# Cross attention in a decoder layer: maxima turned and subtracted in float32, the order of the projections, and slots six iterations behind

## What was changed

The maxima stay float32: they go into a buffer of 32 columns whose last 16 are zero, are transposed as float32, and are the weights of a float32 product with a constant of -1s and 0s, where two bf16 parts and a bf16 constant stood before. On TensorE the query and value projections, the count and the gate come between the scores and the subtraction, and the transpose of a group's rows (`turn2`) behind it. On ScalarE the exponential comes first in the iteration. On all engines a group's steps are one or two iterations earlier, the slots six behind the last tile and not eight.

```diff
-    k[:, K_NEG:K_NEG + H] = -1.0 * (P_[:, None] % H == np.arange(H)[None, :])
+    k[:, K_NEG:K_NEG + H] = -1.0 * (P_[:, None] % 32 == np.arange(H)[None, :])
...
-        mx2 = sb("mx2", [128, 2, H])
-        mparts = sb("mparts", [128, 2, 2 * H], BF16)
-        mT = sb("mT", [128, 2, 2 * H], BF16)
-        negE = sb("negE", [128, H], BF16)
+        mx2 = sb("mx2", [128, 2, 32])
+        mT = sb("mT", [128, 2, 32])
...
             for k in range(NT + 6):                       # ScalarE
-                for m in behind(k, 4):
-                    norm2_start(m)
+                if k < NT:
+                    exp2(k)
                 for c in due(k, 0):
                     if c + 1 < NC:
                         q_copy(c + 1, 0)
                 for c in due(k, 1):
                     if c + 1 < NC:
                         q_copy(c + 1, 1)
-                for c in due(k, 3):
+                for c in due(k, 2):
                     if c < 2:
                         v_copy(NC + 2 + c, P6)
-                if k < NT:
-                    exp2(k)
                 for m in behind(k, 4):
+                    x2T_copy(m)
+                for m in behind(k, 5):
+                    gate_exp_step(m)
+                for m in behind(k, 3):
+                    norm2_start(m)
                     apply2(m)
-                for m in behind(k, 5):
-                    x2T_copy(m)
-                for m in behind(k, 6):
-                    gate_exp_step(m)
...
                         ins = pe.matmul(PS2[t % 2][ps, r, :], mT[ps, t % 2, :],
-                                        negE[ps, r * J:(r + 1) * J, None].to_broadcast([32, J, B]), start=False, stop=True,
+                                        cst[ps, K_NEG + r * J:K_NEG + (r + 1) * J, None].to_broadcast([32, J, B]), start=False, stop=True,
...
-            for k in range(NT + 8):                       # TensorE
+            for k in range(NT + 6):
                 if k < NT:
                     scores2(k)
+                for m in behind(k, 6):
+                    count(m)
+                for m in behind(k, 5):
+                    gate(m)
                 for c in due(k, 0):
                     if c + 1 < NC:
                         project_q(c + 1, 0)
-                for m in behind(k, 3):
-                    project_out2(m)
-                if 2 <= k <= NT + 1:
-                    values2(k - 2)
-                for m in behind(k, 5):
-                    turn2(m)
-                for m in behind(k, 8):
-                    count(m)
-                for m in behind(k, 6):
-                    gate(m)
-                if k < NT:
-                    subtract(k)
                 for c in due(k, 1):
                     if c + 1 < NC:
                         project_q(c + 1, 1)
...
+                for m in behind(k, 3):
+                    project_out2(m)
+                if 2 <= k <= NT + 1:
+                    values2(k - 2)
+                if k < NT:
+                    subtract(k)
+                for m in behind(k, 4):
+                    turn2(m)
...
-                    dve.tensor_copy(negE[:, :], cst[:, K_NEG:K_NEG + H]).then_inc(ones_ready, 1)
+                    dve.memset(mx2[:, :, H:32], 0.0).then_inc(ones_ready, 1)
...
-                link(dve.tensor_reduce(mx2[:, b, :], scores_of(t), AX.X, ALU.max))
-                link(dve.tensor_copy(mparts[:, b, 0:H], mx2[:, b, :]))
-                link(dve.tensor_tensor(mparts[:, b, H:2 * H], mx2[:, b, :], mparts[:, b, 0:H], ALU.subtract))
+                link(dve.tensor_reduce(mx2[:, b, 0:H], scores_of(t), AX.X, ALU.max))
                 if t >= 2:
                     dve.wait_ge(pe_sub, t - 1)
-                dve.transpose(mT[:, b, :], mparts[:, b, :]).then_inc(max_ready, 1)
+                dve.transpose(mT[:, b, :], mx2[:, b, :]).then_inc(max_ready, 1)
...
-            for k in range(NT + 8):                       # VectorE
+            for k in range(NT + 6):
                 if k < NT:
                     maxima(k)
+                for m in behind(k, 6):
+                    route_c(m)
+                for m in behind(k, 5):
+                    route_a(m)
                 if 1 <= k <= NT:
                     turn_probs(k - 1)
...
                 for m in behind(k, 3):
                     moments2(m)
-                for m in behind(k, 4):
+                for m in behind(k, 5):
+                    route_b(m)
+                for m in behind(k, 3):
                     dve.wait_ge(r02, m + 1)
                     newton(NT + GROUPS[m][0], NT + sum(GROUPS[m])).then_inc(shift2, 1)
-                for m in behind(k, 8):
-                    route_c(m)
-                for m in behind(k, 6):
-                    route_a(m)
-                for m in behind(k, 7):
-                    route_b(m)
```

## The computation

```python
q = _rotate(q, sin_q, cos_q)                    # 16 heads, d = 8
k = _rotate(k, sin_k, cos_k)
att = jnp.einsum('bhqd,bhkd->bhqk', q, k) / jnp.sqrt(D)
att = jnp.where(mask, att, -1e9)
att = jax.nn.softmax(att, axis=-1)
y = jnp.einsum('bhqk,bhkd->bhqd', att, v)
... = y.transpose(0, 2, 1, 3).reshape(B, Tq, C) @ W_c
x = _layernorm(x + ...)
# then the experts
scores = jax.nn.softmax(xf @ w_gate, axis=-1)
weights, idx = jax.lax.top_k(scores, 2)
oh = jax.nn.one_hot(idx.reshape(-1), 8)
pos = (jnp.cumsum(oh, axis=0) * oh).sum(-1) - 1   # the slot of a token in its expert
exp_x = exp_x.at[flat_e, pos_c].add(xf[tok] * vmask)
```

## Where the time went without the edit

| | before |
|---|---|
| time, median of 3 | 309.17 us (306.87 to 311.57) |
| profiled execution | 311.98 us |
| its span | 310.2 us |
| PE busy | 184.6 us (60%) |
| DVE busy | 173.7 us (56%) |
| ACT busy | 111.5 us (36%) |
| POOL busy | 125.1 us (40%) |
| POOL scatters (L285), x32 | 31.5 us, 984 ns each |
| DVE maxima (L1201), x16 | 19.6 us, 1222 ns each |

### Its profile

How to read it: one execution, slowest core, us unless ns; L and a number is a source line. 1 busy time by engine, 2 the same in 40 slices (tenths; PEclk the granted TensorE clock), 3 DMA queues, 4 the chain that set the end, 5 groups by cost and what they waited for, 6 DMA issues and landing times.

```text
span 310.2 us, 6744 instructions
## 1 busy us (share of the span) xinstructions
PE 184.6 (60%) x2677; PEld 108.1 (35%) x2677; DVE 173.7 (56%) x510; ACT 111.5 (36%) x232; POOL 125.1 (40%) x120
## 2 busy tenths in 40 slices
PE   2966968865967788884649352430069999640000
PEld 1523754544413344441334232430035654430000
DVE  6987998674445889899826922772003131110284
ACT  2997135347023234532402221300035463440035
POOL 9299841760004023040540063077501756576240
PEclk9975879997587999998857855555569999995555
DMA  7273113998225131230112011011170101011813
GB/s 207 64 240 78 37 45 85 179 191 255 68 65 203 38 69 28 63 69 4 34 38 70 2 34 36 1 43 51 38 267 2 51 34 44 34 52 48 241 48 119
DMA packets 30624, 25.39 MB, mean 82 GB/s; under 512 B 3969, under 2 KB 26382, under 8 KB 30336
## 3 DMA queue, kind: packets, MB, share of 16 engines
q1 hardware_dynamic: 17184, 12.10, 14.2%
q10 hardware_dynamic: 11232, 8.69, 11.6%
q0 software_dynamic: 2176, 4.17, 4.1%
HBM read 10.00 MB, written 9.50 MB: 63 GB/s over the span
## 4 chain that ended last, share of the span: by engine, by line
issue 35%; PE 22%; DVE 20%; ACT 5%; POOL 5%; DMA 4%; SPq 4%; another core or an unknown queue 3%; ACTq 1%; POOLq 0%; DVEq 0%
DVE mx L1201 3%; POOL picks_d L443 2%; DMA VB<-picks_d 2%; PE P L712 2%; PE P L1016 2%; SPq L318 2%; SPq L343 2%; DVE work L1212 2%; PE PA L881 1%; PE PA L730 1%; PE P L1003 1%; DVE VB L1050 1%; PE P L843 1%; PE PB L750 1%
## 5 line engine op out<-in xcount | busy, mean ns | idle before, releaser
L285 POOL DMA_INDIRECT slots_d<-early,slot x32 | 31.5, 984 | 53.5 <-DVE slot L1263 32.6
L443 POOL DMA_INDIRECT picks_d<-wide x32 | 31.3, 979 | 31.8 <-ACT wide L668 23.5
L399 POOL TENSOR_TENSOR ra<-ra,cst 128x512 f32<-128x512 f32 x7 | 8.9, 1269 | 72.2 <-ACT rb L534 55.3
L909 PE MATMUL P<-VB,work 128*32 128x36 f32 x1024 | 17.4, 211 | 14.9 <-DVE O L1176 8.0
L909 PEld LDWEIGHTS P<-VB,work 128*32 128x32 f32 x1024 | 13.6, 119 | 28.3 <-issue 25.5
L1294 DVE TENSOR_TENSOR work<-soft,PA 128x512 f32<-128x512 f32 x4 | 2.8, 688 | 36.8 <-ACT soft L661 36.8
L1212 DVE STREAM_TRANSPOSE work<-soft 128x1024 f32<-128x1024 f32 x16 | 19.3, 1204 | 0.0
L586 ACT ACTIVATE soft<-PB,mcol 128x1024 f32<-128x1024 f32 x8 | 8.9, 1115 | 24.8 <-PE PB L891 24.8
L1003 PE MATMUL P<-cst,wide 128*128 128x128 f32 x32 | 5.9, 314 | 18.0 <-DMA wide<-slots_d 17.3
L1027 PE MATMUL P<-pj,work 128*128 128x128 f32 x64 | 13.2, 288 | 4.8 <-ACT wide L668 4.8
L586 ACT ACTIVATE soft<-PA,mcol 128x1024 f32<-128x1024 f32 x8 | 8.9, 1113 | 19.5 <-PE PA L891 19.5
(11 more groups left out here) (208 smaller groups left out, 523.8 us busy)
## 6 DMA issues: line engine op xcount, KB each, us to landing
VB<-vn SPq DMA_DIRECT2D x48, 72.0 KB, 2.1
slots_d<-blank ACTq DMA_DIRECT2D x1, 2080.0 KB, 16.7
wide<-slots_d SPq DMA_DIRECT2D x8, 260.0 KB, 4.2
picks_d<-blank ACTq DMA_DIRECT2D x1, 2048.0 KB, 16.2
VB<-picks_d SPq DMA_DIRECT2D x8, 256.0 KB, 4.8
fc<-in_fc ACTq DMA_DIRECT2D x1, 1536.0 KB, 6.7
xT<-in_xT SPq DMA_DIRECT2D x4, 256.0 KB, 5.2
ctxT<-in_ctxT ACTq DMA_DIRECT2D x1, 1024.0 KB, 5.2
```

The lines of the kernel that those rows point to most:

```text
L285: pool.indirect_dma_start(out=slots_d, out_offset=bass.IndirectOffsetOnAxis(ap=slot[:, t, k:k + 1], axis=0), in_=xrow[:, t, k, :], in_offs ...
L443: pool.indirect_dma_start(out=picks_d, out_offset=bass.IndirectOffsetOnAxis(ap=et[e][:, j, C:C + 1].bitcast(U32), axis=0), in_=ys[e % YS][ ...
L909: ins = pe.matmul(pv2[32 * g:32 * g + 32, i * G * V9:(i + 1) * G * V9], PT[t % 2][:, h, k, :], VB[:, b, 2 * i2 + k, :, h * V9:(h + 1) * V9 ...
```

## On the chip

Slower: a run takes 3.3% more time than it did.

The changed kernel takes 320.36 us (median of 10 runs, 317.44 to 327.73) against 310.35 us of the kernel before: a ratio of 1.0333, 95% interval 1.0277 to 1.0389. It is slower. Some executions fall in a slower state, and every ratio here compares the fast ones alone, so it can differ a little from the quotient of two medians.

A forecast was written before the change was run, and what follows sets the result against it. The prediction took the quiet tile loop across PE and DVE as the bound, neither having slack. It summed 309 + 9.5 for the tiles - 5 for earlier scatters = 313.7, forecasting 314 us, 301 to 325 in 8 of 10 cases.

The forecast's parts named there:

- the float32 subtraction: Subtraction on PE: two rounds of float32 product estimated at 1.8 us against 0.61 us in bf16, 1.2 us more.
- That it lies on the chain: Quiet loop from maximum through subtraction and scores to next maximum: no slack on PE or DVE, 3.83 us becomes 4.7.
- The tile term: 16 cross attention tiles: 15 x 0.9 = 13.5 us, less 4 us for projections hidden under a maximum; plus 9 to 10.
- its two parts: Tile stage: plus 13.5 us for the longer quiet loop, less 4 us for projections that now hide under a maximum.
- the credit of 5 us for earlier scatters: Kernel's end: third group's eight scatters can start about 10 us earlier; 5 us credited because of stalled routing.
- the one that the prediction feared: Routing of the last two groups: eight scatters put ahead of it should stall it, so 5 of 10 us are credited.

## Afterwards

### Why the prediction was right in direction and too small

The prediction said slower, 314 us with a range of 301 to 325; measured were 320.4 us against 310.4, plus 10 us, where it forecast plus 4.8 over the 309.2 us then known. Its sum had two terms: plus 9.5 us for the tiles, minus 5 us for scatters that can start earlier.

**The main cause is the float32 subtraction, and it was named.** With the two bf16 parts and the bf16 product put back into the changed kernel, and all else left, the time falls from 1.0333 to 0.9952 of the kernel before: 12 us, more than the whole loss. The product takes 1.92 us in 12 of 16 tiles, and about 3 to 3.5 in the four where the granted clock was low, where bf16 took 0.61. The prediction had estimated 1.8.

**That it lies on the chain was right.** With one bf16 maximum in place of the float32 one the changed kernel takes 0.9728 of the time before; the difference of 19 us is nearly the 21 us by which sixteen products are longer at full clock. A quiet iteration grew from 3.83 to 4.72 us between maxima, 0.9 as forecast. In iterations with routing VectorE waits for ScalarE's exponential, which waits for the product: 1.70 us at one such place. In the old order the same float32 product alone, without the rest of the change, costs 1.1% (0.0 to 2.3%) and not 3.8%. That the waits of the new order make the difference is likely, but no run isolates them.

The Trainium skill, page "FP8 and Floating Point Precision", section "TensorE Precision Notes", says that true float32 goes through the array in four passes. The traces agree in direction, but don't give a factor of four: the product has twice the records (256 for 128), each 587 ns and not 384 at full clock, and the whole takes 3.1 times as long.

**The tile term, plus 9.5 us, was sized about right.** Held until the last value products, the scatters don't touch the tiles; the 16 maxima of the changed kernel then lie 89.4 us apart from first to last. The kernel before took 89.0 with one burst of scatters among its tiles, in an interval of 13.5 us; the like interval one group earlier took 5.7, so I take the burst as 7.8 us. 89.4 less 81.2 is 8.2 us, against the 9.5 forecast. (This is worked out, not run: the kernel before wasn't run with its scatters last.) Of its two parts the product's was 13.5 us in the forecast. Between traces that differ in the product alone the 16 maxima lie 11.4 us further apart (108.5 and 97.1, scatters early) and 11.6 (96.0 and 84.4, scatters held).

**The failed step is the credit of 5 us for earlier scatters. It was worth about 1 us.** The prediction took 10 us off the end, gave half back for a stall of the routing, and had no term for the second burst meeting the tiles. Three pieces, from the traces:

- The way from the last tile's maximum to the third group's slots was to lose two iterations, 10 us. It fell from 27.7 to 13.7 us, but 11.05 us of the 27.7 was the wait through the second burst, which is no longer there because the burst now comes earlier. Without it the way became 3.0 us shorter. Norm, gate, choice and count of a group depend on one another, so I take it that two iterations less remove only the gaps between them; no run isolates this.
- The second burst now falls among the tiles and costs them about what it cost behind them. From the eleventh maximum to the last the changed kernel takes 48.5 us, and 30.9 with all scatters last: 17.6 us for its two bursts. Before, they cost 7.8 among the tiles and 11.05 behind, 18.9 us.
- Before, the last sixteen scatters were one row without a gap. Now GpSimd waits 3.48 us before the last four, and the piece from the third group's slots to the last scatter grows by 3.2 us, from 20.3 to 23.4 (rounded). The gap is VectorE's: it stood idle for 3.35 us, up to 224.50, before the first of the four operations that end in these slots (`over`). Without that they would have been there by 222.0, before the twelfth scatter ended at 222.6.

Minus 3.0, minus 1.3, plus 3.2: minus 1.1 us. With the 8.2 of the tiles, and 1.5 us that the first ten intervals lost in this execution to a subtraction at a low clock, that makes the 8.6 us by which the distance from the first maximum to the last scatter grew.

**A stall like the one that the prediction feared was there, but the larger one it didn't see.** It thought that the third group's scatters would stall the routing of the last two groups. Most of the routing went on under twelve scatters, and then came VectorE's 3.35 us. Idle time stands before the same operation in every kernel of the new order, and always begins while scatters run: 1.98 us with one bf16 maximum, 2.67 with the float32 subtraction and the first two bursts held, 2.72 with the bf16 subtraction back, 3.48 with that and the bursts held, and 4.84 with all scatters last. That the scatters cause it is not shown: the kernel before ran scatters there too and had no such wait. What the prediction didn't see is that a burst among the tiles holds up their value products, 64 products and 64 weight loads. They take 0.78 us in quiet and 6.8 us under the second burst: the first 33 at their pace, most of the others in lots of four or five.

**Where a burst starts matters as much as the product.** In the changed kernel the second burst started 3.2 us before the maximum of the last tile but one, and caught that iteration's value products: 14.4 us to the next maximum. With the first two bursts held for the scores of a later tile, the second one for those of the last, it began 3.4 us later by the clock and 6.5 us behind that maximum, just when the value products were done: 7.0 us, and the kernel took 1.0007 of the time before. (The first burst moved too, and the intervals around it gave 1.9 us of the 11.0 in the tiles.) With bf16 back as well it took 0.955, so the rest of the change, with its bursts so placed, gains 14 us. Against that stand two prices that add up, 12 to 14 us for the product and 10 to 12 for the place of the bursts. Only the first is new: the kernel before paid for its two bursts 18.9 us too.

What holds the engines up is not settled. It begins while GpSimd's indirect DMAs run, and happens to long rows of small PE instructions and to VectorE and ScalarE as well: before, these two stood idle for 11.05 and 11.12 us up to 191.1 and 191.2, 1.5 us behind the burst's last scatter. It doesn't always last as long as the scatters do: with all 32 in one row VectorE's 4.84 us ended at 208.79, with 16 scatters still to come. Whether instruction loading, a queue or memory is behind it no run tells apart. The Trainium skill, page "Runtime: NRT & Kernel Launch", section "Instruction fetch mechanics", holds that loading of further instructions is mostly hidden. No run here shows whether that is what fails.

### What to carry to other kernels

A product whose result the same tile's next engine waits for costs nearly its full length. Operations that it saves on the same chain count in full too (the two bf16 parts, 0.37 us a tile, were worth 7 us), but here they bought a product that is 1.31 us longer. Where the subtracted number need only be the same for all scores of a softmax and near their maximum, as here, one bf16 number saves both (0.9728). Starting a burst of indirect DMAs earlier is no gain by itself: look at which rows of small instructions it will meet, and hold the burst by a few microseconds if they end soon.

### What the runs showed of the hardware

- While eight indirect scatters run (10 us, one every 1.28 us), 64 small value products that take 0.78 us otherwise need up to 9.4 us. PE's idle time before these products that nothing explains is 9.9 us in the changed kernel, 3.9 with the first two bursts held, and none with all scatters last. The output projections under the same burst, from 178.06 to 180.12, went at 0.39 us a pair, as in quiet (144.5 to 146.3). So did the first 33 value products behind them; whether the size of a product matters or only how late in the burst it comes, no run tells.
- VectorE stood idle for 1.98 to 4.84 us before the first operation of the last slots (`over`) in the six kernels of the new order, each time from within a row of scatters, and for 11.05 us in the kernel before, with no releaser on the core in the profile.
- Behind such a starved stretch the granted clock was 0.53 (186.8 to 190.3), near the lower of the two levels (1.2 of 2.4 GHz), and the same float32 subtraction took 3.52 us; at a granted clock of 1.0 it took 1.92. The clock also fell without one: from 173.7 to 176.9 it was 0.57 and the subtraction took 3.25 us, after a wait for the routing in which PE worked 1.37 of 3.10 us (168.8 to 171.9).
